# Routed experts' weights as the stationary operand over pairs of token tiles, combine weights as a spread tile

**Profiler page.** How to read it: one execution, slowest core, us unless ns; L and a number is a source line. 1 busy time by engine, 2 the same in 40 slices (tenths; PEclk the granted TensorE clock), 3 DMA queues, 4 the chain that set the end, 5 groups by cost and what they waited for, 6 DMA issues and landing times.

```text
span 173.8 us, 3466 instructions; the slowest of 8 cores (173.0 to 173.8 us)
## 1 busy us (share of the span) xinstructions
PE 161.5 (93%) x1314; PEld 139.7 (80%) x1314; DVE 112.6 (65%) x311; ACT 86.9 (50%) x163; POOL 49.4 (28%) x55
## 2 busy tenths in 40 slices
PE   6886898999969999999997999999999999999992
PEld 5563776779859799878885899889898998888991
DVE  5479999985999979789654435555364544433451
ACT  3446679693985576932355554833146422222210
POOL 5156965999691794200010000001000000000000
PEclk9999699999999999999999999999999999999998
DMA  6899999991000000000000000010000000000000
GB/s 113 229 330 301 336 321 320 320 314 46 0 4 0 0 0 0 4 6 30 0 0 0 4 0 0 0 34 2 2 0 6 0 0 30 4 0 0 0 0 30
DMA packets 4738, 12.09 MB, mean 70 GB/s; under 512 B 625, under 2 KB 1906, under 8 KB 4722
## 3 DMA queue, kind: packets, MB, share of 16 engines
q1 hardware_dynamic: 4722, 11.88, 22.0%
HBM read 11.36 MB, written 0.52 MB: 68 GB/s over the span
## 4 chain that ended last, share of the span: by engine, by line
PE 75%; DVE 11%; DMA 3%; issue 3%; ACT 2%; POOL 1%; SPq 1%; DVEq 0%; ACTq 0%
PE h L885 36%; PE y L1036 18%; PE gps L1020 6%; PE scores L885 4%; DMA loaded<-weights 3%; DVE w_lo L500 3%; PE ops L979 3%; PE scores L957 2%; PE pa L885 2%; DVE g L677 2%; DVE work L585 1%; PE pa L914 1%; PE ops L967 1%; DVE xn L545 1%; PE pa L990 1%
## 5 line engine op out<-in xcount | busy, mean ns | idle before, releaser
L885 PE MATMUL h<-w_hi,xt 128*128 128x512 f32 (+2 forms) x224 | 63.4, 381 | 0.1
L448 POOL TENSOR_TENSOR w_lo<-loaded,w_hi 128x512 fp32r<-128x512 f32 (+2 forms) x31 | 39.2, 1293 | 11.8 <-ACT w_hi L233 11.8
L885 PEld LDWEIGHTS h<-w_hi,xt 128*128 128x128 f32 x224 | 37.4, 189 | 5.1 <-issue 0.3
L314 ACT ACTIVATE g_hi<-gps 128x512 fp32r<-128x512 f32 (+2 forms) x28 | 15.4, 551 | 49.4 <-PE gps L1020 49.4
L685 DVE TENSOR_TENSOR g_lo<-gps,g_hi 128x512 fp32r<-128x512 f32 (+2 forms) x28 | 17.6, 628 | 34.3 <-ACT g_hi L314 34.3
L885 PE MATMUL h<-w_lo,xt 128*128 128x512 f32 (+2 forms) x112 | 32.1, 368 | 0.0
L677 DVE SCALAR_TENSOR_TENSOR g<-g,comb,h 128x176 f32<-128x176 f32 (+6 forms) x88 | 25.1, 342 | 5.5 <-ACT g L307 2.5
L1036 PE MATMUL y<-w_hi,g_hi 128*128 128x256 f32 (+1 forms) x100 | 25.4, 286 | 1.6 <-ACT g_hi L314 1.6
L1036 PE MATMUL y<-w_lo,g_hi 128*128 128x256 f32 (+1 forms) x100 | 24.9, 280 | 0.0
L233 ACT ACTIVATE w_hi<-loaded 128x512 fp32r<-128x512 f32 (+3 forms) x43 | 23.9, 613 | 1.0 <-DMA loaded<-weights 1.0
L885 PEld LDWEIGHTS h<-w_lo,xt 128*128 128x128 f32 x112 | 20.3, 188 | 3.6
(11 more groups left out here) (100 smaller groups left out, 187.7 us busy)
## 6 DMA issues: line engine op xcount, KB each, us to landing
loaded<-weights SPq DMA_DIRECT2D x18, 512.0 KB, 17.0
loaded<-weights SPq DMA_DIRECT2D x4, 256.0 KB, 5.4
out<-xs SPq DMA_DIRECT2D x4, 128.0 KB, 1.9
xs<-x SPq DMA_DIRECT2D x1, 384.0 KB, 6.5
loaded<-weights SPq DMA_DIRECT2D x1, 192.0 KB, 16.3
xs<-x SPq DMA_DIRECT2D x1, 128.0 KB, 2.1
loaded<-weights SPq DMA_DIRECT2D x1, 128.0 KB, 18.3
bias_row<-b_out SPq DMA_DIRECT2D x1, 1.0 KB
```

Source lines behind the costliest of these rows:

```text
L314: copy(g_hi[:r, :n], gps[:r, :n], ACT.Copy).then_inc(ghi_done, 1)
L448: tt(w_lo[:, piece_cols(k)], unsplit(k), w_hi[:, piece_cols(k)].bitcast(F32), ALU.subtract).then_inc(piece_lo_p, 1)
L885: last = mm(to, left(lp, k), right(rp, k), start=start and k == 0, stop=stop and k == KD - 1, skip_group_check=True)
```

**Starting point.**

- time, median of 3 runs: 177.15 us (176.0 to 178.17)
- profiled execution, slowest core: span 173.8 us
- TensorE matmuls: 161.5 us busy (93%), 1314
- TensorE weight loads: 139.7 us busy (80%), 1314
- VectorE: 112.6 us busy (65%), 311
- ScalarE: 86.9 us busy (50%), 163
- GpSimd: 49.4 us busy (28%), 55
- granted clock of TensorE, the eight cores: 0.986 to 1.000
- chain that ended last: PE 75%, DVE 11%, DMA 3%, issue 3%

**Reference program.**

```python
x = x + attn(layernorm(x))            # x (4, 1024, 256); 16 heads of 16; for each token alone,
                                      # softmax over the 16 heads: q_s (16x16) @ k_s.T, then @ v_s
x = x + ffn(layernorm(x))

def ffn(x):                           # E = 16 experts, I = 176 rows each, SH = 352 shared rows, D = 256
    s = sigmoid(xt @ gate_w.T)        # best 2 of 4 groups, then best 4 experts; weights normalised
    combine = ...                     # (tokens, 16), four values not zero in a row
    h1 = einsum('td,eid->tei', xt, W1)
    h3 = einsum('td,eid->tei', xt, W3)
    g = silu(h1) * h3 * combine[:, :, None]
    y = einsum('tei,edi->td', g, W2)
    z = silu(xt @ Ws1.T) * (xt @ Ws3.T) @ Ws2.T
    return y + z
```

**Modification.** Tokens are taken in two pairs of tiles. The 2816 routed rows are cut into 11 slices of 256 rows: 16 rows of each expert, so that a slice is two halves of 128 rows with 8 experts in each. For each pair and slice, `up` now has the weights as stationary operand (128 x 128) and the 256 tokens of the pair as the moving one, so h comes out with rows on partitions and g needs no transpose before `down`. The combine weights can't be a scalar of the partition any more: each is written 16 times into `att` by the last routing step, transposed on TensorE and copied to `spread[p]`, and VectorE multiplies the tile in. The 352 shared rows stay as they were, one unit for each tile, with the 16 gate rows appended to Ws1, so `router` is gone. There are 26 units in place of 28 ticks; y of each tile has its own columns; three banks rotate in place of h1, h3 and gps; the shift of the softmax is in two halves. The weights arrive as 40 pieces (43 before), slice by slice; GpSimd makes the low parts of 38 and VectorE of 2 (31 and 12 before), and all engines' orders are new. A routed slice needs both tiles of its pair.

```diff
+PAIRS = TILES // 2
+PT = 2 * P
+SLICES = E * I // (2 * P)
+ROWS_OF = I // SLICES
+SHARED_CHUNKS = [P, P, SH - 2 * P]
+UNITS = [("shared", 0), ("shared", 1)] + [("routed", 0, u) for u in range(SLICES)]
+UNITS += [("shared", 2), ("shared", 3)] + [("routed", 1, u) for u in range(SLICES)]
...
-LO_ON_VECTOR = {0, 1, 20, 22, 24, 30, 31, 34, 38, 39, 40, 41}
+LO_ON_VECTOR = {0, 1}
...
+        def bank_of(k, third):
+
+            return hb[(2 * k + third) % 3]
+
+        def wait_bank(eng, k, third):
+
+            if 2 * k + third < 3:
+                return
+            user, part = divmod(2 * k + third - 3, 2)
+            if UNITS[user][0] == "shared":
+                eng.wait_ge(g_done if part else glo_done, user + 1)
+            else:
+                eng.wait_ge(glo_done if part else silu_done, user + 1)
...
+            def spread_out(t):
+                act.wait_ge(spread_ps, t + 1)
+                copy(spread[t // 2][:, :, t % 2 * P:t % 2 * P + P], pa[:, :D].rearrange("p (q t) -> p q t", q=2),
+                     ACT.Copy).then_inc(spread_done, 1)
...
-                        vec.tensor_scalar(comb[t][:], wsel, wden[:], None, ALU.mult).then_inc(comb_done, 1)
+                        vec.tensor_scalar(att[:].rearrange("p (e i) -> p e i", i=ROWS_OF), wsel[:, :, None].broadcast_to([P, E, ROWS_OF]),
+                                          wden[:], None, ALU.mult).then_inc(comb_done, 1)
 
             def gated(k):
 
-                t, grp = divmod(k, GROUPS)
-                n = GROUP_ROWS[grp]
+                h3 = bank_of(k, 1)
                 dve.wait_ge(silu_done, k + 1)
-                dve.wait_ge(h3_ps, k + 1)
-
-                for e, c0, c1 in spans(grp):
-                    if e is None:
-                        last = vec.tensor_tensor(g[:, c0:c1], g[:, c0:c1], h3[:, c0:c1], ALU.mult)
-                    else:
-                        dve.wait_ge(comb_done, t + 1)
-                        last = vec.scalar_tensor_tensor(g[:, c0:c1], g[:, c0:c1], comb[t][:, e:e + 1], h3[:, c0:c1],
-                                                        ALU.mult, ALU.mult)
-                last.then_inc(g_done, 1)
+                if UNITS[k][0] == "shared":
+                    dve.wait_ge(h3_ps, k + 1)
+                    vec.tensor_tensor(g[:, :SH], g[:, :SH], h3[:, :SH], ALU.mult).then_inc(g_done, 1)
+                else:
+                    dve.wait_ge(spread_done, 2 * UNITS[k][1] + 2)
+                    vec.tensor_tensor(g[:], g[:], spread[UNITS[k][1]][:].rearrange("p q t -> p (q t)"), ALU.mult).then_inc(scaled_done, 1)
+                    dve.wait_ge(h3_ps, k + 1)
+                    dve.wait_ge(scaled_done, routed_until(k + 1))
+                    vec.tensor_tensor(h3[:], h3[:], g[:], ALU.mult).then_inc(g_done, 1)
...
+            def comb_spread(t):
+
+                pe.wait_ge(comb_done, t + 1)
+                for q in range(2):
+                    last = nc.tensor.transpose(pa[:, q * P:(q + 1) * P], att[:, q * P:(q + 1) * P], ident[:])
+                last.then_inc(spread_ps, 1)
...
             def up(k, third):
 
-                t, grp = divmod(k, GROUPS)
-                n, at = GROUP_ROWS[grp], AT_GROUP[grp] + third * KD * GROUP_ROWS[grp]
-                at_least(pe, g_done if third else silu_done, k)
-                first = () if grp or third else (n_hi[1], n_lo[1], t + 1)
-                product((h3 if third else h1)[:, :n], tokens(xt[t]), weight(at, n, 0, n), *first,
-                        pieces=0 if t else pieces_until(at + KD * n)).then_inc(h3_ps if third else h1_ps, 1)
+                unit, bank = UNITS[k], bank_of(k, third)
+                wait_bank(pe, k, third)
...
+                if unit[0] == "shared":
+                    t = unit[1]
+                    at, n = (AT_S3, SH) if third else (AT_S1, SH + E)
...
+                else:
+                    p, at = unit[1], AT_ROUTED + unit[2] * SLICE + third * PART
+                    if third == 0 and unit[2] == 0:
+                        pe.wait_ge(n_lo[1], 2 * p + 2)
+                    if p == 0:
+                        pe.wait_ge(piece_hi, pieces_until(at + PART))
+                    for q in range(2):
+                        for w, part in ((w_hi, 0), (w_hi, 1), (w_lo, 0)):
+                            if p == 0 and w is w_lo:
+                                wait_split(pe, pieces_until(at + PART))
+                            for k2 in range(KD):
+                                first = at + (2 * k2 + q) * P
+                                last = mm(bank[:, q * PT:(q + 1) * PT], w[:, first:first + P], xt[p][:, part, k2, :],
+                                          start=w is w_hi and part == 0 and k2 == 0, stop=w is w_lo and k2 == KD - 1,
+                                          skip_group_check=True)
+                last.then_inc(h3_ps if third else h1_ps, 1)
...
+                    for t in range(2):
+                        for q in range(2):
+                            onto(g_hi, w_hi, q, t)
+                            onto(g_hi, w_lo, q, t)
+                    pe.wait_ge(glo_done, k + 1)
+                    for t in range(2):
+                        for q in range(2):
+                            last = onto(g_lo, w_hi, q, t, stop=final and q == 1)
...
-            g_transposed(26)
-            up(27, 0)
-            up(27, 1)
-            down(26)
-            g_transposed(27)
-            down(27)
+            up(24, 1)
+            up(25, 0)
             down(23)
-            up(25, 0)
...
             up(25, 1)
             down(24)
             down(25)
```

More of the change, by code:

```diff
@@ L42, with shared_until, routed_until @@
 PAD = 32
[L46 to L65, removed]
+PAIRS = TILES // 2
[5 more added lines that the diff above has]
+UNITS += [("shared", 2), ("shared", 3)] + [("routed", 1, u) for u in range(SLICES)]
+assert SLICES * ROWS_OF == I and ROWS_OF * (E // 2) == P
+def shared_until(k):
+    return sum(unit[0] == "shared" for unit in UNITS[:k])
+def routed_until(k):
+    return k - shared_until(k)
 AT_QK = 0
@@ L71 @@
 AT_WO = AT_V + KD * D
[L72 to L82, removed]
+AT_S1 = AT_WO + KD * D
+AT_S3 = AT_S1 + KD * (SH + E)
+AT_S2 = AT_S3 + KD * SH
+AT_ROUTED = AT_S2 + len(SHARED_CHUNKS) * D
+PART = KD * 2 * P
+SLICE = 3 * PART
+WCOLS = AT_ROUTED + SLICES * SLICE
+PIECE = 512
+PIECE_AT = [AT_QK, AT_QK + PIECE, AT_V, AT_WO, AT_S1, AT_S3, AT_S2] + list(range(AT_ROUTED, WCOLS, PIECE)) + [WCOLS]
 PIECES = len(PIECE_AT) - 1
-LOAD_AT = [col for col in PIECE_AT if col < AT_GROUP[0]]
-LOAD_AT += [col for first, end in zip(AT_GROUP, AT_GROUP[1:]) for col in range(first, end, LOAD)] + [WCOLS]
+LOAD_AT = [col for col in PIECE_AT if col < AT_ROUTED] + list(range(AT_ROUTED, WCOLS, SLICE)) + [WCOLS]
 LOADS = len(LOAD_AT) - 1
@@ L130, in build @@
         at = sb("at", [P, 2, KD * P], F32R)
-        xt = [sb(f"xt{t}", [P, 2, KD * P], F32R) for t in range(TILES)]
+        xt = [sb(f"xt{p}", [P, 2, KD, PT], F32R) for p in range(PAIRS)]
+        spread = [sb(f"spread{p}", [P, 2, PT]) for p in range(PAIRS)]
         vg, att = sb("vg", [P, SETS, 2 * PAD]), sb("att", [P, D])
@@ L362, in _ @@
[L362 to L373, removed]
+            split_piece(15)
+            softmax_exp(1, 0)
+            n2_hi(0)
+            values_out(2)
+            router_exp(0)
+            values_grouped(1)
@@ new lines, in _ @@
+            softmax_exp(1, 1)
+            split_piece(16)
+            qk_out(2, 1)
+            silu(0)
+            split_piece(17)
+            spread_out(0)
+            split_piece(18)
+            att_hi(1)
+            split_piece(19)
+            x1_out(1)
+            g_split(0)
+            n2_hi(1)
+            values_grouped(2)
+            silu(1)
+            router_exp(1)
+            softmax_exp(2, 0)
+            g_split(1)
+            qk_out(3, 0)
+            split_piece(20)
@@ L374, in _ @@
+            silu(2)
+            split_piece(21)
+            spread_out(1)
+            softmax_exp(2, 1)
+            g_split(2)
+            silu(3)
+            values_out(3)
+            qk_out(3, 1)
+            split_piece(22)
             g_split(3)
             silu(4)
-            n2_hi(1)
-            router_exp(1)
+            split_piece(23)
+            split_piece(24)
+            split_piece(25)
             g_split(4)
+            split_piece(26)
             silu(5)
-            split_piece(42)
+            split_piece(27)
@@ L474, in _ @@
             inverse_deviation(0, 0)
-            split_piece(2, 3)
+            inverse_deviation(0, 1)
+            split_piece(2)
+            inverse_deviation(0, 2)
+            inverse_deviation(0, 3)
             add_bias(0)
[L477 to L481, removed]
-            inverse_deviation(1, 0)
-            split_piece(12, 13, 14)
-            add_bias(1)
-            split_piece(15, 16, 17, 18, 19, 21, 23, 25, 26, 27, 28, 29)
-            inverse_deviation(1, 1)
-            split_piece(32, 33, 35, 36, 37, 42)
-            add_bias(2)
```

(252 more changed lines are left out.)

464 lines of the change are left out of this document (218 added, 246 removed).

**Predicted.** TensorE's instruction stream was taken to bound the kernel from about 60 us on. From 177.15 us, 9.7 us (nearly all the 88 transposes) and 1 us came off and 3 us for seams went on: 169.5 us, range 164 to 175 us.

**Outcome.** New time over old: 1.028, so slower.

The kernel after takes 180.68 us (median of 4 runs, 180.19 to 181.37) where the kernel before takes 176.57 us in the same runs (175.44 to 178.17): ratio 1.028, 95% interval 1.024 to 1.032. It is slower by 4.1 us; 169.5 us had been forecast.

A forecast was written before the change was run, and what follows sets the result against it.

The forecast's parts named there:

- the steady part: From about 60 us to the end: TensorE's instruction stream bounds; routed unit 4.28 us, five-group 512-row cost 4.65 us each before.
- The sum: Whole kernel, from matmul pitches: 118.9 becomes 109.2 us, 9.7 us less; then 177.15 - 9.7 - 1 + 3 = 169.5 us.
- waits at two seams: At the first routed unit of each pair: the only loss set against the savings, 3 to 4 us more of TensorE's standing still.
- each pair's first routed unit waits for norms and routing: Start of each pair: TensorE waits for both tiles' norms and routing, VectorE's long serial chains; 3 to 4 us more at both.
- The strongest way to the other side: Tile 1's routing late behind tile 2's softmax: TensorE stands some 6 us before each pair, about 178 us; no separate chance given.
- Three passes of VectorE at some 0.65 us: In each routed unit: VectorE needs three passes of some 0.65 us, below the unit's 4.28 us.
- the 1 us given back between 40 and 60 us: Between 40 and 60 us, VectorE nearly full and TensorE pausing a little: VectorE loses ten pieces, 1 us counted back.

**Why the prediction was wrong.**

The main cause of the slowdown is TensorE's clock, not the work that the change moved. In its first 60 us the new order leaves TensorE standing or with tiny matmuls in more places, the granted clock falls to its lower level there (24.0 us on the slowest core, at most 4.9 us before), and the dense work behind each such place runs at half speed. To this comes one standstill of TensorE of 2.0 to 4.1 us, for instructions that came late. Thirteen more filler matmuls in these places, with everything else of the change as it is, brought 180.68 us down to 171.89 us, 2.5% under the kernel before. The same thirteen with 16 columns in place of 256 gave 178.15 us: of the 8.8 us, some 6.3 or more were the clock's.

- **That the steady part is bound by TensorE's stream, and a unit costs 4.28 us where a group cost 4.65: right.** Measured 2.85 + 1.41 = 4.26 us, back to back from 131 us on. That 24 matmuls of 256 columns cost the same as 12 of 512 held, and the transposes' time was saved.
- **The sum took every matmul at its pitch at full clock: this step failed.** The pitches were read from 150 us on, where the clock is full, and carried over to a kernel whose first third is ordered anew. The slowest core of the profiled execution had 24.0 us at the lower level against at most 4.9 us before. Each microsecond at the lower level cost 0.38 us, by the cores of the kernel with narrow fillers, so the 19.1 us more are an estimated 7.3 us.
- **That nothing else would be added but waits at two seams: failed.** In the middle of the second tile's 64 tiny matmuls TensorE stood still for 2.0 to 4.1 us on all cores, with no wait of its own, while the weights kept the DMA engines full. It went on 2.2 to 2.5 us after the start of a 16 KB packet of the instruction queue, on every core. Holding back the later weights took this to 0.5 us at most and the time to 175.80 us. So the standstill is real and costs with the low clock behind it 4.9 to 6.0 us by that kernel (by all its runs, or by the five at 173.93 to 175.74 us), but 2.5 us by the kernel with narrow fillers, in which it is gone too; how the 8.8 us divide beyond the 6.3 stays open within that. Clock and standstill together, an estimated 7.3 + 4.0 = 11.3 us on that core, make up the miss of 180.68 - 169.5 = 11.2 us.
- **Where each pair's first routed unit waits for norms and routing, 3 to 4 us more of standing still for both: about right in size.** At the first such seam TensorE's waits are 0.4 + 0.4 + 0.6 + 0.8 + 0.9 = 3.1 us, at the second 0.3 + 0.9 + 0.7 + 0.6 + 0.7 = 3.2 us, 6.3 together. But the kernel before waited too: over the whole kernel 7.8 to 10.2 us a core, against 11.7 to 12.8 us after without the standstill, some 3 us more. What the forecast left out is what the waits of the first pair did to the clock.
- **The strongest way to the other side, about 178 us by TensorE standing 6 us at each seam behind VectorE: the time came near, by another mechanism.** Each seam cost half of that, and VectorE was not what held the kernel: with its added multiply left out altogether, 19.9 us of work, only 0.9 us of TensorE's waits were gone.
- **Three passes of VectorE at some 0.65 us: mis-sized, without effect.** The multiply of two SBUF operands took 0.90 us on average; the room in a unit of 4.26 us covered it.

The Trainium skill, in TensorE: Matmul & The Clock Gate, section What's actually happening, says that the array's clock is throttled by default and activity releases it. The traces with fillers agree: wide fillers kept 1.000 on seven cores, narrow ones left 0.932 on two. The Trainium skill, on the same page, section HAM oscillation — how this bites in real kernels, tells of the throttle coming back in long waits for DMA; here waits of 0.6 to 0.9 us with small work between them went with a clock of 0.74 to 0.75 from 40 to 60 us.

The kernel before lives by the same means: its fillers after the first four made narrow, it went from 175.46 us to 178.34 us, with 16.7 to 24.0 us a core at the lower level where it had 5.5 to 11.0 us. It had fillers where its own order had gaps. The change moved the gaps; it carried twelve fillers too, but not to all the new ones.

The fillers' own price is small. At full clock two of them take 1.03 us and three 1.46 us, 0.43 us for one more, so thirteen are 5.6 us; TensorE's waits on core 5, without the standstill, fell from 11.7 to 8.7 us, so some 2.6 us are paid. 169.5 + 2.6 = 172.1 us, where 171.89 us was measured. The narrow fillers lead to the same place: the line through their cores stands at 167.3 us with nothing at the lower level, and a run's time is 1.8 us over its slowest core's, which makes an estimated 169.1 us. With the clock kept and the standstill gone the sum of the forecast was about right; that its smaller terms were each right is not shown, the 1 us given back between 40 and 60 us among them.

**What to carry to other kernels.**

A sum by pitches holds at the clock at which the pitches were read. Where a change reorders the sparse part of a kernel, ask for each stretch whether TensorE stays busy enough there to keep its clock, and count what the dense work behind a gap would take at half speed; then place the fillers anew with the order. Before blaming the mechanism of a change, compare the mean granted clock of every core with before: 0.933 against 0.986 on the slowest core was the first sign here. And look whether a mean of 1.000 is one: time ahead of a core's first clock entry counts as full. To tell the clock from the place in the instruction stream, run the same fillers wide and narrow.

**What the runs showed of the hardware that was not expected.**

- TensorE's instruction stream can come late while weights are loaded: 2.0 to 4.1 us at the same instruction on all eight cores, with the DMA engines 0.99 busy; 0.5 us or nothing with the transfers held back, and nothing once a few instructions were added ahead of it. It ended 2.2 to 2.5 us after the start of a 16 KB packet of the instruction queue on every core.
- Half-width matmuls cost half: 24 of 256 columns took 2.85 us where 12 of 512 took 2.78 us, weight loads included.
- VectorE's multiply of two SBUF operands slows down while GpSimd is at work on SBUF operands of its own, and one with an operand in PSUM does not. The groups of core 5 of the kernel after, from 56 to 108 us, with GpSimd splitting weights, and then from 120 to 175 us, without:

```profile
L743 DVE TENSOR_TENSOR g<-g,spread 128x512 f32<-128x512 f32 x10 | 11.6, 1163 | 2.8 <-ACT spread L307 1.4 <-ACT g L318 1.4
L746 DVE TENSOR_TENSOR hb<-hb,g 128x512 f32<-128x512 f32 x10 | 7.0, 700 | 1.7 <-PE hb L1129 0.8
...
L746 DVE TENSOR_TENSOR hb<-hb,g 128x512 f32<-128x512 f32 x11 | 7.7, 700 | 3.9 <-PE hb L1129 3.0
...
L743 DVE TENSOR_TENSOR g<-g,spread 128x512 f32<-128x512 f32 x11 | 7.6, 690 | 3.9 <-ACT g L318 2.7 <-ACT spread L307 1.2
```

  1.16 us against 0.69 us for the first, 0.70 us both times for the second. Taken one by one, the fifteen of the first kind with no GpSimd instruction beside them took 0.65 to 0.69 us, three of them from 56 to 108 us, and the seven that overlap GpSimd's work 0.75 to 1.75 us. The Trainium skill, in Advanced Engine Details and Errata, section GPSIMD Details, names such a conflict for VectorE instructions with two SBUF inputs; this trace agrees.
